# Attention with scores three graphs ahead instead of two, and the work around it reordered on each engine

**Profiler page.** How to read it: one execution, slowest core, us unless ns; L and a number is a source line. 1 busy time by engine, 2 the same in 40 slices (tenths; PEclk the granted TensorE clock), 3 DMA queues, 4 the chain that set the end, 5 groups by cost and what they waited for, 6 DMA issues and landing times.

```text
span 367.5 us, 7659 instructions; the slowest of 8 cores (365.8 to 367.5 us)
## 1 busy us (share of the span) xinstructions
PE 346.0 (94%) x2524; PEld 299.7 (82%) x2524; DVE 268.8 (73%) x1074; ACT 218.0 (59%) x722; POOL 175.6 (48%) x250
## 2 busy tenths in 40 slices
PE   4998899998999999999999999999999997999986
PEld 3887687877687999898889989998988776888864
DVE  3748766889868887777667666778763496769994
ACT  2556786997544354545654533555544389959871
POOL 2150557786732556644555532476622207526562
PEclk9999899999999999999999999999999999999999
DMA  7842036220100049140026021005002000000101
GB/s 185 241 125 66 2 66 108 66 67 13 55 2 0 1 70 84 21 129 0 2 36 138 0 79 52 1 3 107 2 0 66 0 3 1 2 24 23 45 22 64
DMA packets 13078, 18.11 MB, mean 49 GB/s; under 512 B 880, under 2 KB 13040, under 8 KB 13040
## 3 DMA queue, kind: packets, MB, share of 16 engines
q1 hardware_dynamic: 12896, 17.44, 21.1%
q10 hardware_dynamic: 144, 0.20, 0.2%
HBM read 16.06 MB, written 1.57 MB: 48 GB/s over the span
## 4 chain that ended last, share of the span: by engine, by line
PE 74%; ACT 10%; DVE 9%; issue 3%; DMA 2%; POOL 1%; POOLq 0%; SPq 0%; DVEq 0%
PE bank L338 17%; PE bank L340 16%; PE bank L339 16%; ACT probs L732 6%; PE bank L594 5%; PE bank L609 4%; PE bank L607 4%; PE bank L472 4%; DVE probs L1089 3%; PE bank L486 2%; PE bank L585 2%; PE bank L451 2%; DVE row_abs L1099 2%; DMA x<-x_in 2%; ACT probsT L741 1%
## 5 line engine op out<-in xcount | busy, mean ns | idle before, releaser
L338 PE MATMUL bank<-weights_high,odd_high 128*128 128x384 f32 x240 | 91.0, 379 | 0.0
L339 PE MATMUL bank<-weights_low,odd_high 128*128 128x384 f32 x240 | 80.4, 335 | 0.0
L732 ACT ACTIVATE probs<-probs,neg_row_max 128x128 f32<-128x128 f32 x192 | 74.7, 399 | 6.0 <-DVE row_abs L1099 6.0
L956 POOL TENSOR_TENSOR probs<-probs,inv_kept 128x512 f32<-128x512 f32 x44 | 45.6, 1063 | 62.7 <-DVE inv_kept L1107 62.6
L340 PE MATMUL bank<-weights_high,odd_high 128*128 128x384 f32 x216 | 72.6, 336 | 0.0
L338 PEld LDWEIGHTS bank<-weights_high,odd_high 128*128 128x128 f32 x240 | 45.3, 189 | 3.2 <-issue 0.2
L339 PEld LDWEIGHTS bank<-weights_low,odd_high 128*128 128x128 f32 x240 | 45.3, 189 | 3.0
L1089 DVE CUSTOM_DVE_ANT_0 probs<-adj,bank 128x128 f32<-128x128 f32 x192 | 43.3, 281 | 3.5 <-PE bank L451 3.5
L340 PEld LDWEIGHTS bank<-weights_high,odd_high 128*128 128x128 f32 x216 | 40.5, 188 | 0.0
L1218 DVE TENSOR_TENSOR qT<-bank,vectors 128x384 f32<-128x384 f32 x48 | 26.6, 554 | 18.1 <-PE bank L340 18.0
L832 ACT ACTIVATE probsT<-bank,o_sum 128x384 f32<-128x384 f32 x24 | 14.0, 582 | 40.4 <-DVE bank L1266 40.4
(11 more groups left out here) (109 smaller groups left out, 832.9 us busy)
## 6 DMA issues: line engine op xcount, KB each, us to landing
weights<-weight SPq DMA_DIRECT2D x17, 576.0 KB, 5.0
vectors<-vector SPq DMA_DIRECT2D x19, 192.0 KB, 8.5
x<-x_in SPq DMA_DIRECT2D x8, 192.0 KB, 7.1
y_out<-x SPq DMA_DIRECT2D x8, 192.0 KB, 1.9
adj<-adj_in SPq DMA_DIRECT2D x2, 256.0 KB, 9.7
consts<-consts_in ACTq DMA_DIRECT2D x1, 192.0 KB, 3.1
```

Of the source, the lines that this page charges most:

```text
L338: pe.matmul(to, left_high, right_high, start=c == 0, stop=False)
L339: pe.matmul(to, left_high, right_low, start=False, stop=False)
L732: ins = act.activation(probs[:, a % 2, h], probs[:, a % 2, h], ACT.Exp, scale=-1.0, bias=neg_row_max[:, a % 2, h:h + 1], accum_out=row_sum ...
L956: pool.tensor_tensor(probs[:, a % 2, at], probs[:, a % 2, at], inv_kept[:, a % 2, at].unsqueeze(2).to_broadcast([128, PER_CHUNK, NODES]), ...
```

**Starting point.**

| what | before |
|---|---|
| time, median of 3 runs (lowest to highest) | 369.83 us (369.63 to 370.08) |
| profiled execution, its own time | 369.66 us |
| span of its slowest core in the trace | 367.5 us |
| spans of the other cores | 365.8 to 367.2 us |
| busy on that core: TensorE / VectorE / ScalarE / GpSimd | 346.0 / 268.8 / 218.0 / 175.6 us |
| first attention, steps of graphs 0 to 7 | about 42 to 106 us |
| late attention, steps of graphs 0 to 7 | about 308 to 363 us |
| four exponentials of one chunk (L732) | 1.54 us |
| one chunk normalised by GpSimd (L956) | 1.063 us |
| two chunks normalised by VectorE (L1114) | 2.14 us |
| one weight rounded by ScalarE (L711) | 1.17 us |

**Task.**

```python
def attention(h, bias, Wq, Wk, Wv, bv, Wo, bo):      # blocks 1 and 4
    q, k, v = heads(h @ Wq.T), heads(h @ Wk.T), heads(h @ Wv.T + bv)
    s = einsum("bqhd,bkhd->bhqk", q, k) * 384 ** -0.5 + bias    # bias: 2*adj in block 1, adj in block 4
    s = where(any(s != 0, -1), s, -inf)
    p = nan_to_num(softmax(s))
    return einsum("bhqk,bkhd->bqhd", p, v).reshape(b, n, 384) @ Wo.T + bo

h = relu(layernorm(x)); x = x + attention(h, ...)               # 1
h = relu(layernorm(x)); x = x + convolution(h, adj, ...)        # 2, one layer
h = relu(layernorm(x)); x = x + convolution(h, adj, ...)        # 3, two layers
h = relu(layernorm(x)); x = x + attention(h, ...)               # 4
```

**Patch.** The probabilities and their row statistics get three buffers, and values three instead of six. Three graphs' scores are made before the first step, with k chunk 0 of the second group; k chunks 1 and 2 are both projected in step 0; scores of graph a + 3 are made in step a, for a from 0 to 4. ScalarE's exponentials in step a move on by two chunks: (a+2, 1), (a+2, 2) and (a+3, 0) in place of (a+1, 2), (a+2, 0) and (a+2, 1). GpSimd normalises all chunks of the last graph. Weight 6 is rounded and split in step 5 in place of step 3, the transposes that VectorE keeps are other ones, and in the last three steps the moments, deviations and the first convolution's h are taken up elsewhere in each order. The `% 2` of the attention's buffers becomes `% AHEAD` everywhere, as in `add_bias` below.

```diff
-SPLIT_IN_STEP = {0: 3, 1: 4, 2: 5, 3: 6, 9: 7, 11: 8, 13: 9, 17: 10, 19: 11, 21: 12, 25: 13, 26: 14, 28: 15, 32: 16}
+SPLIT_IN_STEP = {0: 3, 1: 4, 2: 5, 5: 6, 9: 7, 11: 8, 13: 9, 17: 10, 19: 11, 21: 12, 25: 13, 26: 14, 28: 15, 32: 16}
 VECTORS = 5
-PROBS_BY_VECTOR = ((5, 1), (6, 0), (6, 1), (6, 2), (7, 1), (7, 2))
-
-VALUES = 6
+PROBS_BY_VECTOR = ((5, 1), (6, 0), (6, 2), (7, 0), (7, 2))
+
+AHEAD, VALUES_AHEAD = 3, 2
+
+VALUES = 3
...
-        probs = sb("probs", [128, 2, HEADS, NODES])
+        probs = sb("probs", [128, AHEAD, HEADS, NODES])
...
             begin = ([("v", 0, 0), ("h", 1, 2), ("v", 1, 0)] if late else [("h", 1, 2), ("v", 0, 0), ("v", 1, 0)])
-            begin += [("q", 1, m) for m in range(CHUNKS)]
+            begin += [("q", 1, m) for m in range(CHUNKS)] + [("k", 1, 0)]
             steps = []
             for t in range(GRAPHS):
                 steps += [("t", t, m) for m in range(CHUNKS)]
-                if t + 2 < GRAPHS:
-                    steps.append(("v", t + 2, 0))
-                steps += [("k", 1, m) for m in {0: (0,), 1: (1, 2)}.get(t, ())]
+                if t + VALUES_AHEAD < GRAPHS:
+                    steps.append(("v", t + VALUES_AHEAD, 0))
+                if t == 0:
+                    steps += [("k", 1, 1), ("k", 1, 2)]
             return first + begin + steps
...
                     project_q(n, 0)
                 for m in range(1, CHUNKS):
                     project_q(n, m)
+                scores(a0 + 2)
+                project_k(n, 0)
             def attention_step(a):
                 t, n = a % GRAPHS, a // GROUP + 1
-                if t + 2 < GRAPHS:
+                if t + VALUES_AHEAD < GRAPHS:
                     transpose_probs(a, 0)
-                    scores(a + 2)
+                    if 0 < t < GRAPHS - AHEAD:
+                        scores(a + AHEAD)
                     transpose_probs(a, 1)
                     transpose_probs(a, 2)
                     if t > 0:
                         project_out(a - 1)
-                    project_v(a + 2)
-                    if t == 1:
+                    project_v(a + VALUES_AHEAD)
+                    if t == 0:
+
+                        scores(a + AHEAD)
                         project_k(n, 1)
+                        project_k(n, 2)
                     weigh_values(a, 0)
                     weigh_values(a, 1)
                     weigh_values(a, 2)
-                    if t < 2:
-                        project_k(n, 2 * t)
                     return
                 transpose_probs(a, 0)
...
                         round_hT(n, c)
                     exponentials(a0, 1)
                     exponentials(a0, 2)
+                    keep_q(n, 0)
                     exponentials(a0 + 1, 0)
-                    keep_q(n, 0)
+                keep_q(n, 1)
                 exponentials(a0 + 1, 1)
-                keep_q(n, 1)
+                keep_q(n, 2)
                 exponentials(a0 + 1, 2)
-                keep_q(n, 2)
             def attention_step(u, a):
                 t = a % GRAPHS
                 keep_probsT(a, 0)
+                if t == 0:
+                    keep_probsT(a, 1)
+                    keep_probsT(a, 2)
+                    exponentials(a + 2, 0)
+                    exponentials(a + 2, 1)
+                    if u in SPLIT_IN_STEP:
+                        round_weight(SPLIT_IN_STEP[u])
+                    exponentials(a + 2, 2)
+                    exponentials(a + 3, 0)
+                    return
+                if t + VALUES_AHEAD == GRAPHS - 1:
+                    round_headsT(a - 1)
+                    exponentials(a + 2, 1)
+                    keep_probsT(a, 2)
+                    normalise_of_step(u - 1)
+                    exponentials(a + 2, 2)
+                    if u in SPLIT_IN_STEP:
+                        round_weight(SPLIT_IN_STEP[u])
+                    return
+                round_headsT(a - 1)
+                if t + VALUES_AHEAD < GRAPHS:
+                    exponentials(a + 2, 1)
+                keep_probsT(a, 1)
                 if a == GRAPHS - 2:
                     keep_gT(0)
-                if t + 2 < GRAPHS:
-                    if t > 0:
-                        round_headsT(a - 1)
-                    if t + 3 == GRAPHS:
-                        exponentials(a + 1, 1)
-                        keep_probsT(a, 1)
-                    if t > 0:
-                        exponentials(a + 1, 2)
-                    if t + 3 < GRAPHS:
-                        keep_probsT(a, 1)
-                    keep_probsT(a, 2)
-                elif t + 2 == GRAPHS:
-                    exponentials(a + 1, 1)
-                    exponentials(a + 1, 2)
+                keep_probsT(a, 2)
+                if t + VALUES_AHEAD < GRAPHS:
+                    exponentials(a + 2, 2)
+                if t + AHEAD < GRAPHS:
+                    exponentials(a + 3, 0)
                 if u == FIRST_CONV - 1:
                     conv_exponentials(0)
-                if t + 2 == GRAPHS:
-                    round_headsT(a)
-                elif u < FIRST_CONV:
-                    if t + 1 == GRAPHS:
-                        normalise_of_step(u - 2)
+                if FIRST_CONV - VALUES_AHEAD <= u < FIRST_CONV:
                     normalise_of_step(u - 1)
+                if u in SPLIT_IN_STEP:
+                    round_weight(SPLIT_IN_STEP[u])
                 if a == LAST:
                     round_last_headsT()
                 elif t + 1 == GRAPHS:
-                    round_headsT(a)
-                if u in SPLIT_IN_STEP:
-                    round_weight(SPLIT_IN_STEP[u])
-                if t + 2 < GRAPHS:
-                    exponentials(a + 2, 0)
-                if t + 4 < GRAPHS:
-                    exponentials(a + 2, 1)
-                elif t + 3 == GRAPHS:
                     round_headsT(a)
...
             def normalise_probs(a):
                 pool.wait_ge(sums_guarded, a + 1)
-                for m in range(CHUNKS if a % GRAPHS < GRAPHS - 1 else 1):
+                for m in range(CHUNKS):
                     at = slice(m * PER_CHUNK, (m + 1) * PER_CHUNK)
-                    pool.tensor_tensor(probs[:, a % 2, at], probs[:, a % 2, at],
-                                       inv_kept[:, a % 2, at].unsqueeze(2).to_broadcast([128, PER_CHUNK, NODES]),
+                    pool.tensor_tensor(probs[:, a % AHEAD, at], probs[:, a % AHEAD, at],
+                                       inv_kept[:, a % AHEAD, at].unsqueeze(2).to_broadcast([128, PER_CHUNK, NODES]),
                                        ALU.mult).then_inc(probs_ready, 1)
             def attention_step(u, a):
+                if a == GRAPHS - 3:
+                    deviation_in_step(u - 1)
+                if a == GRAPHS - 2:
+                    split_gT(0)
                 if a % GRAPHS + 1 < GRAPHS:
                     normalise_probs(a + 1)
                 add_out_bias(a)
-                if a == GRAPHS - 3:
-                    split_gT(0)
-                elif u < FIRST_CONV:
-                    if a == GRAPHS - 2:
-                        deviation_in_step(u - 1)
+                if GRAPHS - 3 <= u < FIRST_CONV:
                     deviation_in_step(u)
                 if u in SPLIT_IN_STEP:
                     split_weight(SPLIT_IN_STEP[u])
             def add_bias(a, m):
                 dve.wait_ge(scores_made, a + 1)
-                if a % GRAPHS >= 2:
-
-                    dve.wait_ge(probsT_made, CHUNKS * (a - 2) + m + 1)
+                if a % GRAPHS >= AHEAD:
+
...
-            def normalise_probs(a):
-                dve.wait_ge(sums_guarded, a + 1)
-                for m in range(1, CHUNKS):
-                    at = slice(m * PER_CHUNK, (m + 1) * PER_CHUNK)
-                    dve.tensor_tensor(probs[:, a % 2, at], probs[:, a % 2, at],
-                                      inv_kept[:, a % 2, at].unsqueeze(2).to_broadcast([128, PER_CHUNK, NODES]),
-                                      ALU.mult).then_inc(last_probs_ready, 1)
...
                     add_bias(a0, 2)
                     find_abs(a0, 2)
                     keep_v(a0 + 1)
+                    invert_sums(a0)
+                    add_bias(a0 + 1, 0)
+                    find_abs(a0 + 1, 0)
+                    add_bias(a0 + 1, 1)
                 else:
                     add_bias(a0, 0)
                     find_abs(a0, 0)
@@ -1163,52 +1167,61 @@
                     find_abs(a0, 1)
                     find_abs(a0, 2)
                     keep_v(a0 + 1)
-                add_bias(a0 + 1, 0)
-                find_abs(a0 + 1, 0)
-                add_bias(a0 + 1, 1)
+                    add_bias(a0 + 1, 0)
+                    find_abs(a0 + 1, 0)
+                    add_bias(a0 + 1, 1)
+                    invert_sums(a0)
                 find_abs(a0 + 1, 1)
                 add_bias(a0 + 1, 2)
-                invert_sums(a0)
                 find_abs(a0 + 1, 2)
```

(118 more changed lines are left out.)

1 line of the change is left out of this document (removed).

**Predicted.** The prediction took TensorE to set the attention's pace wherever it has work, with ScalarE and VectorE nearly level. Gains of 2.3 us (late attention) and 2.2 us (first) summed to 4.5 us: 365.3 us, between 362.4 and 368.6.

**After the run.** Change in run time: -0.35%.

| | before | after |
|---|---|---|
| time, median | 369.97 us | 368.62 us (367.66 to 369.65) |
| ratio to before, 95% interval | | 0.9965 (0.9954 to 0.9977) |
| profiled execution, its own time | 369.66 us | 369.65 us |
| span of its slowest core | 367.5 us | 366.6 us |

What follows compares the result with a forecast made beforehand.

Steps and rivals of the forecast that it cites:

- the first attention, counted at 2.2 us: First attention: 2.2 us gained of 4.0 us listed, as weight rounding makes ScalarE the longer engine there.
- a wait of 1.34 us for the first probabilities: First attention: TensorE waits 1.34 us for the first probabilities, part of the 4.0 us listed.
- 1.0 us in which TensorE stands in the step of graph 5: First attention, graph 5: TensorE stands 1.0 us of 7.2, part of the 4.0 us listed.
- the 1.17 us of rounding: First attention: weight rounding, 1.17 us each in three steps, makes ScalarE the longer engine.
- 6.5 us a step: Middle step of the late attention: TensorE busy 6.50 of 6.50 us, ScalarE 6.18, VectorE 5.87.
- The clock, priced at 1.7 us: First attention: TensorE works at a granted clock of 0.72 through 6 us, costing 1.7 us.
- The late attention, counted at 2.3 us: Late attention: up to 3.2 us from start and end, 2.3 counted; the final chain stays.
- TensorE's wait of 1.5 us for ScalarE's q: Late attention's start: TensorE stands 1.8 us of 12.5, 1.5 for q; graph 2's scores and k chunk 0 can run there.
- VectorE's wait for the last graph's exponentials: Near the late attention's end: VectorE waits 2.9 us; goes with exponentials a step earlier.
- its normalisation of 2.14 us: Near the late attention's end: VectorE normalises two chunks itself in 2.14 us; goes with exponentials a step earlier.
- The way to a slower time: ScalarE's transpose copies queue behind earlier exponentials, 0.5 us in each of 12 steps, 6 us against 4, 372 us; slower: 0.12.

**Why the prediction was wrong.**

**The forecast direction was right and the size wrong.** 4.5 us were forecast and 1.35 us measured (369.97 to 368.62 us, ratio 0.9965, interval 0.9954 to 0.9977). The time lies just above the range of 362.4 to 368.6.

**The main cause: the first attention, counted at 2.2 us, gave nothing at full clock. This is the term that failed.** From the first scores to the first product of the convolution it takes 81.25 us in place of 80.91, while the late attention became 1.7 us shorter. The prediction listed three things in the first attention, 4.0 us in all: a wait of 1.34 us for the first probabilities, a lowered clock in the step of graph 0 (1.7 us), and 1.0 us in which TensorE stands in the step of graph 5. It counted 2.2 us of them, and left the rest to ScalarE's weight rounding. The wait of 1.34 us did go. The standing at graph 5 didn't: it grew from 1.0 to 1.55 us. The clock is told below. The gain of the first steps was lost again in the later ones, which are measured here against the same steps of the late attention:

- VectorE's order in the steps of graphs 5 and 6 is a new loss, the largest. TensorE waits 1.40 us for headsT_low (the low part of the weighed values, read by the output projection) and 0.94 us for probsT (the kept transpose of the probabilities) while VectorE does layer-norm moments and other work ahead of them. Before, the scores of a later graph stood in that place and covered part of such a wait (0.5 us was left). Against the late attention, which has no such moments, the stretch from the weighing of graph 4's values to that of graph 6's takes 1.8 us more; in the kernel before it took 0.7 us more. With the moments put behind, the two waits fell to 0.46 and 0.44 us, this stretch shrank by 1.4 us and the first attention by 0.65, as the work came back at the hand-over to the convolution; the kernel took 366.8 us.
- GpSimd holding VectorE up is the other new loss. Weights are now rounded later in a step, so GpSimd's split of 2.66 us meets VectorE's guard of the inverted sums (an operation on 128x12 values that zeroes the factor of all-zero rows), which then takes 1.14 us instead of 0.17, twice. With a one-input operation in its place all sixteen took 0.17 us, the first attention shrank by 0.75 us and the kernel took 367.4 us. By the Trainium skill, "SBUF — State Buffer", section "Who interferes with whom", a VectorE instruction with two inputs in SBUF contends with a GpSimd one that reads SBUF and a tensor_reduce doesn't; both halves agree with the trace. The prediction didn't look for this.
- ScalarE being full is an old loss that the change doesn't cure. The steps of graphs 1 to 4 take 28.7 us against 26.6 in the late attention, which has no weights to round; apart from the guard's 0.7 us, about 1.5 us of that is left. The kernel before already took 2.3 us more than its late attention there, with ScalarE busy without a pause from 61 to 81 us. The prediction named the 1.17 us of rounding, but took its 6.5 us a step from a late step. With the rounding (and GpSimd's split with it) moved from the steps of graphs 1, 2 and 5 to those of 4, 5 and 6, the early steps came down to 6.5 to 6.9 us. That gained no time, as the step of graph 5 then took 10.5 us and the clock fell: 369.86 us.

With the guard and the moments mended together the first attention takes 79.9 us in the trace, 1.3 less than the changed kernel and 1.0 less than before, while the time (ratio 0.9941, 0.9916 to 0.9966) doesn't separate this from either alone. With the weights moved as well it takes 81.9 us, as the moved split and the moved layer-norm work then queue up on GpSimd.

**The clock, priced at 1.7 us, was real but smaller, and little of its gain reached the slowest core.** In the trace it was read from, the two cores whose clock fell in the step of graph 0 took 82.1 us for the first attention and those at full clock 80.9 to 81.1, so it cost 1.1 to 1.2 us. 70 of 232 core records of the kernel before have a mean clock of 0.997 or less, but they are spread: 28 of 29 executions have such a core. Not each of them is a fall that costs time: on core 5 of that trace the clock was 0.91 in the first 13 us and 1.00 in the attention. After the change it is 11 of 96, in 6 of 12 executions. The median span of the cores at full clock fell from 365.8 to 364.5 us, which is 1.3 us and fits the two attentions (1.7 less 0.3). That of the slowest core fell from 367.7 to 366.0, only 0.4 more: six executions still have a core with a lowered clock, and others a core that started late. In the profiled execution it is a core whose first scores came 2.9 us later than another's.

**The late attention, counted at 2.3 us, gave 1.7: right in its mechanism, somewhat too large.** From the last convolution product to the last matmul it takes 77.05 us in place of 78.76, on cores with full clock. TensorE's wait of 1.5 us for ScalarE's q is gone, and so are VectorE's wait for the last graph's exponentials and its normalisation of 2.14 us. With k chunk 0 (the first third of k's projection for graphs 4 to 7) put back from ahead of the step of graph 0 into it, in both attentions, the kernel took 371.2 us, 2.6 us more than the changed one. So that one part of the change is worth more than the whole net gain, and without it the change is a loss. At full clock it is worth 0.6 us in the late attention and 1.0 in the first; the rest is the clock, which then fell on every core of the trace and cost 1.4 to 1.6 us each time.

**The way to a slower time**, ScalarE's copies queueing behind exponentials for 0.5 us a step and 372 us in all, didn't happen as priced. Copies by ScalarE cost TensorE 0.2 us in the first attention; the late copies are VectorE's.

What stays open: why the slowest core lies further above the others in the changed kernel (1.5 us) than with the moments behind (0.6), and how long the first attention would be with ScalarE relieved without new waits in the steps of graphs 5 and 6.

**What to carry to other kernels.**

Take a step's length from the stage that the change acts in: the same step with one more side job (here 1.14 us of rounding) is bound by another engine. After moving a wait's cause away, read what each in-order engine does directly ahead of the next thing that TensorE needs; side work that was hidden behind another operation stands in the open once that operation has moved. To tell a new loss from an old one, make the same comparison in the kernel before: here a full ScalarE looked like the cause, and had cost as much already. Fill the place where TensorE would stand with work that is ready: one projected chunk there was worth 2.6 us, most of it by keeping the clock up and by the first attention.

**What the runs showed of the hardware.**

- A VectorE operation of 0.17 us on 128x12 took 1.14 and 1.83 us while a GpSimd operation of 2.62 to 2.66 us ran, and ended with it. A one-input reduce of the same size never took more than 0.17 us.
- TensorE's granted clock fell to the lower of its two levels (1.2 against 2.4 GHz) for part of a stretch right after one in which it stood 1.8 of 5 us, and also (0.50 from 86 to 88 us, with the weights rounded in the steps of graphs 4 to 6) right after single waits of only 1.1 and 2.1 us with four transposes between them. It did so on some cores and not on others, at the same place of the same program: on core 0 of the kernel with k chunk 0 in the step of graph 0 the clock was 0.50 from 45 to 48 us, on core 2 it was 1.00.
- Matmuls of the first projection were 0.43 us apart for its first five on one core and 0.23 on another in the same execution, at a granted clock of 1.00 in both. With the 1.8 us that it began later, that core's first scores came 2.9 us later, in code that the change doesn't touch.
